# Graph attention layer: the first eight tiles of x loaded singly from two queues instead of in pairs from one

**Profile.** One profiled execution on the slowest core, in us unless ns is written; L12 is line 12 of the kernel. 1 busy time (PEld: TensorE's weight loads), 2 busy tenths in 40 slices (PEclk: granted clock), 3 DMA queues, 4 the chain that ended last, 5 costly groups with the idle time before them and its releaser, 6 DMA issues.

```text
span 226.7 us, 4491 instructions; the slowest of 8 cores (222.6 to 226.7 us)
## 1 busy us (share of the span) xinstructions
PE 207.2 (91%) x1717; PEld 120.8 (53%) x1717; DVE 168.9 (75%) x303; ACT 141.4 (62%) x206; POOL 38.8 (17%) x69
## 2 busy tenths in 40 slices
PE   2469897795999999999999999999999999999993
PEld 1269862342555555555555555555555555555551
DVE  2589977869999955999997489999638696552005
ACT  3497788579999644787986286799516284442000
POOL 2478800650000005500000420000006000000000
PEclk9999999996799999999999999999999999999999
DMA  6999999999990002999920199200005942000004
GB/s 137 346 259 169 147 151 135 133 197 193 154 160 9 0 3 38 161 152 203 214 72 1 18 165 193 93 0 3 0 3 83 171 126 89 3 0 3 0 0 185
DMA packets 13433, 23.62 MB, mean 104 GB/s; under 512 B 995, under 2 KB 7139, under 8 KB 13412
## 3 DMA queue, kind: packets, MB, share of 16 engines
q0 software_dynamic: 8640, 14.68, 43.3%
q1 hardware_dynamic: 4624, 8.65, 12.2%
q10 hardware_dynamic: 148, 0.01, 0.0%
HBM read 21.24 MB, written 4.19 MB: 112 GB/s over the span
## 4 chain that ended last, share of the span: by engine, by line
PE 75%; DMA 7%; POOL 6%; issue 4%; DVE 3%; ACT 3%; DVEq 0%; SPq 0%; POOLq 0%; ACTq 0%
PE acc L815 21%; PE acc L816 21%; PE acc L817 21%; DMA mask<-gate_row 4%; PE acc_rest L828 3%; PE acc_rest L832 3%; DMA x_sb<-in_x 3%; PE acc_rest L830 3%; POOL rstd L327 2%; ACT open_d L380 1%; POOL mask L307 1%; PE acc L864 1%; POOL var_eps L322 1%; POOL shift L331 1%; POOL minus_mean L324 1%
## 5 line engine op out<-in xcount | busy, mean ns | idle before, releaser
L815 PE MATMUL acc<-h_hi,prob_hi 128*128 128x460 f16 x256 | 92.3, 361 | 0.9 <-DVE prob_lo L639 0.9
L817 PE MATMUL acc<-h_hi,prob_lo 128*128 128x460 f16 x256 | 92.4, 361 | 0.0
L816 PE MATMUL acc<-h_lo,prob_hi 128*128 128x460 f16 x256 | 92.3, 361 | 0.0
L420 ACT ACTIVATE prob<-score,dots 128x512 f32<-128x512 f32 x64 | 43.4, 715 | 21.9 <-DVE score L632 21.9
L646 DVE SCALAR_TENSOR_TENSOR prob_lo<-prob,prob_hi 128x1024 f16<-128x1024 f32 x31 | 37.8, 1220 | 11.5 <-ACT prob_hi L435 11.5
L435 ACT ACTIVATE prob_hi<-prob 128x1024 f16<-128x1024 f32 x31 | 32.8, 1057 | 16.7 <-PE acc L817 14.5
L817 PEld LDWEIGHTS acc<-h_hi,prob_lo 128*128 128x128 f16 x256 | 25.0, 98 | 25.6 <-issue 1.1
L313 POOL DMA_DIRECT2D mask<-gate_row x12 | 15.7, 1852 | 125.9 <-ACT gate_row L409 125.9
L815 PEld LDWEIGHTS acc<-h_hi,prob_hi 128*128 128x128 f16 x256 | 24.9, 97 | 20.5 <-DVE prob_lo L639 1.4
L816 PEld LDWEIGHTS acc<-h_lo,prob_hi 128*128 128x128 f16 x256 | 25.0, 98 | 19.0 <-issue 0.7
L632 DVE SCALAR_TENSOR_TENSOR score<-s_row,d_steep,mask 128x512 f32<-128x512 f32 x48 | 33.8, 745 | 1.7 <-DMA mask<-gate_row 1.7
(11 more groups left out here) (72 smaller groups left out, 195.8 us busy)
## 6 DMA issues: line engine op xcount, KB each, us to landing
mask<-in_adj POOLq DMA_DIRECT2D x16, 512.0 KB, 17.2
mask<-gate_row POOLq DMA_DIRECT2D x12, 512.0 KB, 9.0
x_sb<-in_x SPq DMA_DIRECT2D x8, 512.0 KB, 9.1
out<-x_sb SPq DMA_DIRECT2D x16, 256.0 KB, 3.0
w_src_b<-in_w_src SPq DMA_DIRECT2D x1, 256.0 KB, 12.0
score<-in_w_dst ACTq DMA_DIRECT2D x1, 2.0 KB
score<-in_b ACTq DMA_DIRECT2D x1, 0.0 KB
w_sb<-in_w ACTq DMA_DIRECT2D x1, 4.0 KB, 6.4
```

The source lines that it names most:

```text
L420: nc.scalar.activation(prob[:, q % 2, half, :], score[:, q % 2, half, :], ACT.Exp, bias=dots[:, j, 0:1]).then_inc(prob_ready, 1)
L815: nc.tensor.matmul(out_main, p_hi, hi[:, 0:MAIN], start=start, stop=False)
L816: nc.tensor.matmul(out_main, p_hi, lo[:, 0:MAIN], start=False, stop=False)
L817: last = nc.tensor.matmul(out_main, p_lo, hi[:, 0:MAIN], start=False, stop=stop)
```

**Old kernel.**

- Time, median of 3 runs: 228.75 us (226.72 to 229.09)
- Time of the profiled execution: 228.53 us
- Its span on the slowest core (core 1): 226.7 us
- Spans of cores 0 to 7: 222.6, 226.7, 223.7, 222.7, 223.1, 224.2, 225.5, 223.2 us
- Mean granted TensorE clock, cores 0 to 7: 1.000, 0.985, 1.000, 0.998, 0.999, 0.996, 0.990, 0.997
- PE busy: 207.2 us (91%)
- DVE busy: 168.9 us (75%)
- ScalarE busy: 141.4 us (62%)
- GpSimd busy: 38.8 us (17%)
- x_sb<-in_x in the chain that ended last: 3%
- mask<-gate_row (DMA) in that chain: 4%

**Task.**

```python
def _L0_gnn_ref(node_features, adjacency_matrix, attn_w_src, attn_w_dst, attn_b):
    s_src = jnp.einsum('bnh,h->bn', node_features, attn_w_src)
    s_dst = jnp.einsum('bnh,h->bn', node_features, attn_w_dst)
    scores = s_src[:, :, None] + s_dst[:, None, :] + attn_b[0]
    scores = jax.nn.leaky_relu(scores, negative_slope=0.2)
    adj = adjacency_matrix.astype(jnp.float32) + jnp.eye(N, dtype=jnp.float32)[None]
    scores = jnp.where(adj == 0, -jnp.inf, scores)
    attn = jax.nn.softmax(scores, axis=-1)
    return jnp.einsum('bij,bjh->bih', attn, node_features)

# x: (8, 2048, 512) float32, adj: (8, 2048, 2048) int32
h = jnp.maximum(_layernorm(x, axis=-1), 0.0)
x = x + _L0_gnn_ref(h, adj, ...)
```

**Modification.** The first eight tiles of x (pairs 0 to 3) are loaded one tile (256 KB) at a time, each with a semaphore of its own. SyncE issues tiles 0, 2, 4 and 6 and then pairs 4 to 7 as before; ScalarE issues tiles 1, 3, 5 and 7 among its three small loads. DVE and ScalarE wait for a tile instead of a pair, in the first eight tiles.

```diff
+    SPLIT = 4
...
-        x_loaded = [sem(f"x_loaded{k}") for k in range(K)]
+        x_loaded = {k: sem(f"x_loaded{k}") for k in range(SPLIT, K)}
+        x_tile_loaded = [sem(f"x_tile_loaded{t}") for t in range(2 * SPLIT)]
...
+        def wait_x(eng, t):
+
+            if t < 2 * SPLIT:
+                eng.wait_ge(x_tile_loaded[t], 16)
+            else:
+                eng.wait_ge(x_loaded[t // 2], 16)
...
         @block.sync
         def _(sp):
-            for k in range(K):
+            for t in range(0, 2 * SPLIT, 2):
+                sp.dma_start(x_sb[:, t, :], x_tiles[:, t, :]).then_inc(x_tile_loaded[t], 16)
+            for k in range(SPLIT, K):
                 tiles = slice(2 * k, 2 * (k + 1))
                 sp.dma_start(x_sb[:, tiles, :], x_tiles[:, tiles, :]).then_inc(x_loaded[k], 16)
...
             def normalise(t):
-                act.wait_ge(x_loaded[t // 2], 16)
+                wait_x(act, t)
...
+            def load_x(t):
+                act.dma_start(x_sb[:, t, :], x_tiles[:, t, :]).then_inc(x_tile_loaded[t], 16)
+
+            load_x(1)
             act.dma_start(w_dst_row, w_dst.rearrange("(a h) -> a h", a=1)).then_inc(rows_loaded, 16)
             act.dma_start(bias_row, attn_b.rearrange("(a h) -> a h", a=1)).then_inc(rows_loaded, 16)
+            load_x(3)
             act.dma_start(w_sb[:, :, :], w_cols).then_inc(columns_loaded, 16)
+            load_x(5)
+            load_x(7)
             act.wait_ge(consts_ready, 1)
...
             def norm_stats(k):
-                dve.wait_ge(x_loaded[k], 16)
                 for t in range(2 * k, 2 * (k + 1)):
+                    wait_x(dve, t)
                     nc.vector.bn_stats(stats[:, t, :], x_sb[:, t, :]).then_inc(stats_raw, 1)
```

**Predicted.** Early waits for x and then a chain of small GpSimd operations bound the kernel where the change acts; PE is full from about 60 us. 228.75 - 0.6 = 228.15 us; predicted 228.1 us, range 225.6 to 230.0 us.

**Outcome.** Run time stayed within half a per cent, up by 0.45%.

The changed kernel took 228.93 us (median of 20 runs, 228.28 to 229.79) against 228.13 us for the kernel before, run beside it 20 times (226.72 to 229.09). The ratio is 1.0045, with a 95% interval of 1.0031 to 1.0059. A gain of 0.6 us had been forecast; 0.8 us were lost.

What follows compares the result with a forecast made beforehand.

Steps and rivals of the forecast that it cites:

- A second queue fills the hole in the transfers from 4 to 6 us: Transfers of x at 147 GB/s against 349 afterwards; filling them completely gains 1.2 us, at about even odds.
- Four more issues on ScalarE end long before its first normalisation: ScalarE's start: four more issues of about 0.4 us each end well before 7.4 us and cost nothing.
- Pair 3 pins GpSimd whatever pair 1 does: Early statistics: pair 3's end at about 12.5 us, holding GpSimd at 12.70 us; earlier pair 1 alone gains nothing lasting.
- The strongest way to a slower kernel: ScalarE's queue: w_sb behind tiles 1 and 3 delays PE's first transposes 2 to 3 us; time 231.2 us.
- Part of the effect may be lost at the wait near 51 us: Mask loads and gate additions keep transfers busy until 51.04 us, where DVE waits 1.75 us; part of the gain may go.
- a shorter wait there could spare the slowest core its low clock: Near 51 us: a slightly shorter wait could spare the core with mean clock 0.985; the way to over 1% faster.

**Why the forecast of a small gain was wrong.**

**The main cause of the 0.45%.** The second queue adds no bytes per microsecond and spoils the order in which the tiles of x land. With one queue they land in the order of need. With two, SyncE's queue and ScalarE's share the transfers, and ScalarE's falls behind: in the first 10 us it moved 0.695 MB where SyncE's moved 1.385 MB (medians over the eight cores). So while tile 3 is awaited, SyncE's queue moves tiles 4 and 6, and while tile 5 is awaited, pairs of the later four. DVE starts on tile 3 0.64 us later and on tile 5 1.8 us later than before (medians over the cores), and GpSimd issues the first mask load 1.85 us later. With the single tiles kept and all of them put back in SyncE's queue, the kernel took 227.04 us, 0.37% less than before the change. With pairs kept and only pairs 1 and 3 moved to ScalarE's queue it took 229.80 us, 0.85% more. So the second queue is the loss, and the single tiles are not. Below, a tile is taken when DVE starts on its statistics.

The cause has two parts, a queue that lags and less urgent work in the other. Tile 5 is issued at about 3 us in the changed kernel (two issues take 0.94 us from 2.93 us on core 1) and at about the same time with all tiles in SyncE's queue (the sixth of eight issues that take 3.73 us from 0.73 us, an estimate). It is taken at 12.13 us in the one and at 9.97 us in the other, so a late issue by itself does not delay it. With pairs 4 to 7 held back until tile 5 had landed, it was taken at 10.87 us and the ratio was 1.001; tile 3 stayed at 9.35 us, since tiles 4 and 6 still moved beside it. With the odd tiles issued ahead of the small loads, it was taken at 10.04 us and the ratio was 1.000, though pairs 4 to 7 were issued as early as in the changed kernel. So the delay of tile 5 needs both parts: taking away either one gave most of it back.

Why ScalarE's queue lags is settled only in part. From 8 to 10 us on core 1 both queues moved the same number of packets (249 and 244), but about 127 of ScalarE's were small ones of its small loads, so it moved 0.24 MB against 0.47 MB. From 4 to 6 us, however, it moved 22 packets against 99. And with the small loads ahead of all its tiles, and their packets through by 4 us on core 1, it still moved only 0.68 MB in the first 10 us; its tiles had started later. Issuing the odd tiles ahead of the small loads took away the small packets and the late start together, so what each of the two costs is open.

The Trainium skill, "DMA: Bandwidth & Descriptors", section "Issuing engines are not separate DMA queues", says that DMAs of all issuing engines run on the same 16 DMA engines and interleave, and that several issuers save only issue time. The trace agrees: 2.12 MB in the first 10 us before, 2.08 MB after. Its section "Queues, rings and completion order" says that each DMA engine goes round robin, packet by packet, between the queues that it has work for. The trace agrees from 8 to 10 us, with 249 and 244 packets, and not from 4 to 6 us, with 99 and 22; whether ScalarE's queue had work on every engine then, no run here shows.

**Step by step.**

- *A second queue fills the hole in the transfers from 4 to 6 us, worth up to 1.2 us, 0.6 us in the mean.* This step failed, and the sum hung on it. The stretch on core 1 went from 147 to 103 GB/s, so the term was worth nothing, and the order of landing cost 0.8 us in its place. What makes the hole was not found; it is there with one queue and single tiles too (120 GB/s). The measured 228.93 us lies within the forecast range of 225.6 to 230.0 us, and the change within 1%, but that says nothing for the mechanism: the forecast of 228.1 us is what the kernel before took in 20 runs (228.13 us), as its sum had started from 228.75 us.
- *Four more issues on ScalarE end long before its first normalisation, so they cost nothing.* As time of ScalarE this is right: its table load ended at 5.2 us, and the first normalisation started at 7.43 us on core 1 (7.44 before). But the step looked at the issuer alone and not at what its queue does to the order of landing, which is where the 0.8 us came from.
- *Pair 3 pins GpSimd whatever pair 1 does.* Right, and it worked against the change: DVE started on tile 2 1.1 us earlier in the median, which bought nothing, and on tiles 3 and 5 later, which was paid for.
- *The strongest way to a slower kernel is w_sb behind tiles 1 and 3, with PE's first transposes 2 to 3 us later and a time of 231.2 us.* The direction came true, the mechanism did not. The transposes started 1.7 us later on core 1 (10.1 against 8.4 us), but the chain that ended last goes from the load of an odd tile through DVE and GpSimd. Something near it does come true when all odd tiles stand ahead of the small loads: PE waited until 10.20 us for the bias and the weight row, ScalarE stood still for 4.00 us, and the gate row came 2.05 us later than before. Even there the kernel took 227.67 us and not 231.2 us.
- *Part of the effect may be lost at the wait near 51 us, and a shorter wait there could spare the slowest core its low clock.* This came true for a delay instead of a gain: the change made the wait shorter by coming later to it, and core 1 had the full clock. It is why a delay of 2.9 us became 0.8 us.

**Where 2.9 us became 0.8 us.** ScalarE writes the gate row, which is added to the masks, 2.9 us later (43.85 against 40.92 us, medians over the cores). A core that neither waits for the gate row's DMA nor loses its clock pays nearly all of it. Core 3 started the first score step whose masks get the gate row by DMA (unit 4) at 49.03 us before and 51.53 us after, and its span went from 222.7 to 225.2 us, 2.5 us each time. But the time is set by the slowest core, and before the change that was core 1, which waited 1.75 us at this step for the gate row's DMA. PE idled 3.2 us there, its mean granted clock was 0.66 of full speed from 50 to 60 us (so part of that stretch ran at 1.2 GHz instead of 2.4), and from this step to the end it took 175.7 us. In the changed kernel the waits at this step are 0 to 0.61 us instead of 0 to 1.93 us. The same core had the full clock from 50 to 60 us and took 173.7 us to the end. Of its 3.5 us of later gate row, 1.8 us went into the wait and 2.0 us came back by the clock.

The executions bear this out. In 43 of the kernel before and 20 of the changed one, cores with a mean clock above 0.992 went from 223.5 to 226.0 us, the slowest core from 226.1 to 227.1 us, and the share of cores at 0.992 or less fell from 33% to 8%. The low clock came only with a wait, and not with every wait: in the eight profiles every core with such a clock had waited 0.57 us or more at this step, but core 5 of the kernel before waited 1.93 us, kept the full clock and took 173.5 us to the end. No run took the wait away by itself.

Of the 2.9 us, 1.85 us are there at the first mask load, and 1.1 us are lost between the first and the fifth (29.02 - 16.85 = 12.2 us, 11.1 before). GpSimd's small operations take 1.1 to 1.25 us instead of 0.72 us when DVE has gone on to its dot products and masks. Before the change two groups of them fell into that time on core 1, after it three. The Trainium skill, "SBUF — State Buffer", section "Who interferes with whom", says that a DVE instruction with two SBUF inputs contends with a GpSimd instruction that reads SBUF. The trace agrees in that the long ones (1.11, 1.24 and 1.23 us on core 1) all start after 20 us, when DVE's statistics are done; no run here isolated it.

**What stays open.** Why single tiles in one queue beat pairs by 0.37% is not settled. Tile 2 is taken 1.5 us earlier, but the gate row only 0.3 us, and the slowest core of its profile has a span of 224.6 us against 226.7 us. It is not the clock of single cores alone: the median core took 223.3 us in the mean over twelve executions, 224.1 us before. In its profile all eight cores start on tile 0 at 3.4 to 3.9 us, where before four of them started at 4.1 us and four at 5.2 to 6.7 us. Nor was it found what makes the hole in the transfers, and why ScalarE's queue moves so few packets in it.

**What to carry to other kernels.**

Before a load is moved to a second queue, ask what will then move beside it. Two queues share the same bandwidth, so everything in the first queue that is needed later gets a share ahead of what is needed now, unless the two advance in step. A single queue in the order of need is a schedule in itself. And where the metric is the slowest core, compare the cores one by one: what cost a core with the full clock 2.5 us cost the metric 0.8 us, because the slowest cores had been slow by a wait and a low clock that the delay took away.

**What was not expected of the hardware.**

- Small packets can take turns beside large ones. From 8 to 10 us SyncE's queue moved 249 packets with 0.47 MB and ScalarE's 244 packets with 0.24 MB, since 150 of the packets were under 512 bytes. With the small loads ahead of the tiles, 146 small packets moved from 3 to 4 us beside 167 of SyncE's with 0.30 MB, and took 8.2% of the DMA engines' time where the others took 93.6%. So a small packet costs little time itself; it costs its own queue a turn. This does not hold in every stretch (22 packets against 99 from 4 to 6 us).
- Two loads that share from the start end together and late. With pair 0 in one queue and pair 1 in the other, pair 0 was taken at 8.04 us instead of 4.07 us on core 1, and pair 1 at once behind it. Part of that is a slower start: 0.41 MB were moved in the first 4 us instead of 0.54 MB (medians over the cores).
- The same wait can cost a core its clock or not. Of two cores that waited 1.75 and 1.93 us at the same step, with PE busy 6.80 and 6.73 us of the 10 us from 50 to 60 us, one was granted 0.66 of the full clock in that stretch and took 175.7 us to the end, the other 1.00 and 173.5 us.
